# Turning the MLP stage's operands by transposing DMA in place of TensorE transposes

**Profile.** How to read it: one execution, slowest core, us unless ns; L and a number is a source line. 1 busy time by engine, 2 the same in 40 slices (tenths; PEclk the granted TensorE clock), 3 DMA queues, 4 the chain that set the end, 5 groups by cost and what they waited for, 6 DMA issues and landing times.

```text
span 2190.4 us, 28479 instructions
## 1 busy us (share of the span) xinstructions
PE 2030.6 (93%) x10640; PEld 1027.0 (47%) x10640; DVE 1236.5 (56%) x2099; ACT 719.1 (33%) x1003; POOL 539.0 (25%) x416
## 2 busy tenths in 40 slices
PE   7966777598869999999999999999999999999998
PEld 6432333376634444444444444444444444444443
DVE  4877999777962726446372735536272644627242
ACT  1465778665631303122130312213041222303020
POOL 0165888554420201112020211202021110202001
PEclk9997999798979999999999999999999999999999
DMA  6244332389940011010101011010101101010000
GB/s 241 86 171 166 115 115 96 102 236 259 273 151 20 20 58 39 20 39 20 39 20 55 19 43 39 20 39 20 39 20 58 39 20 39 20 39 20 20 20 20
DMA packets 96119, 157.45 MB, mean 72 GB/s; under 512 B 7426, under 2 KB 41730, under 8 KB 95235
## 3 DMA queue, kind: packets, MB, share of 16 engines
q1 hardware_dynamic: 96004, 155.77, 21.7%
HBM read 100.69 MB, written 63.41 MB: 75 GB/s over the span
## 4 chain that ended last, share of the span: by engine, by line
PE 80%; DVE 7%; DMA 4%; issue 4%; ACT 2%; POOL 1%; SPq 1%; DVEq 0%; ACTq 0%; POOLq 0%
PE psum L1557 30%; PE psum L1578 30%; PE psum L1433 9%; DMA arena<-in_x 3%; PE psum L1425 3%; PE psum L1484 2%; PE psum L1396 1%; PE psum L1475 1%; DVE ring L1165 1%; DVE arena L1109 1%; DVE bn L942 1%; PE psum L1493 1%; DVE bn L1117 1%; PE psum L1407 1%; PE psum L1414 1%
## 5 line engine op out<-in xcount | busy, mean ns | idle before, releaser
L1557 PE MATMUL psum<-arena 128*128 128x512 f16 x3072 | 676.8, 380 | 1.6 <-DVE arena L1282 1.5
L1578 PE MATMUL psum<-arena 128*128 128x512 f16 x3072 | 667.3, 380 | 0.0
L815 ACT ACTIVATE arena<-psum,b1p,sc 128x512 f32<-128x512 f32 x256 | 199.2, 778 | 1038.5 <-PE psum L1557 1038.5
L1578 PEld LDWEIGHTS psum<-arena 128*128 128x128 f16 x3072 | 300.8, 98 | 363.7 <-issue 2.2
L1557 PEld LDWEIGHTS psum<-arena 128*128 128x128 f16 x3072 | 300.4, 98 | 352.6 <-issue 5.7
L532 POOL TENSOR_TENSOR va<-va,mhalf 128x4 f32<-128x4 f32 x80 | 90.8, 1138 | 1285.7 <-DVE va L935 1262.7
L1349 DVE SCALAR_TENSOR_TENSOR arena<-psum,sc,arena 128x512 f32<-128x512 f32 x64 | 48.1, 751 | 581.1 <-PE psum L1578 581.1
L1326 DVE SCALAR_TENSOR_TENSOR arena<-arena,sc 128x512 f16<-128x512 f32 x256 | 243.9, 953 | 9.1
L1433 PE MATMUL psum<-m_parts,taps 128*128 128x512 f16 x768 | 183.6, 390 | 69.7 <-DVE taps L1065 69.6
L1323 DVE TENSOR_SCALAR arena<-arena,sc 128x512 f16<-128x512 f32 x256 | 140.2, 548 | 105.7 <-ACT arena L815 105.3
L1433 PE MATMUL psum<-m_parts,arena 128*128 128x512 f16 x768 | 177.9, 383 | 1.4 <-ACT arena L802 1.4
(11 more groups left out here) (161 smaller groups left out, 1850.2 us busy)
## 6 DMA issues: line engine op xcount, KB each, us to landing
arena<-in_x SPq DMA_DIRECT2D x16, 1024.0 KB, 10.3
x_scratch<-arena SPq DMA_DIRECT2D x16, 1024.0 KB, 4.4
taps<-taps_copies SPq DMA_DIRECT2D x64, 256.0 KB, 3.9
y_scratch<-arena SPq DMA_DIRECT2D x32, 512.0 KB, 6.1
arena<-y_scratch SPq DMA_DIRECT2D x15, 1024.0 KB, 7.1
arena<-x_scratch SPq DMA_DIRECT2D x15, 1024.0 KB, 5.5
out<-arena SPq DMA_DIRECT2D x15, 1024.0 KB, 5.1
taps<-taps_copies SPq DMA_DIRECT2D x64, 128.0 KB, 4.1
```

Source lines behind the costliest of these rows:

```text
L815: act.activation(h32[:, hc % 4, :], bank(hc % 2), ACT.Gelu, scale=scale(C_W1), bias=b1p[:, hc:hc + 1])\
L1557: last = pe.matmul(bank(hc % 2), w1_sb[:, a, k, hc * P:(hc + 1) * P], gt[:, b, k, :], start=(n == 0), stop=(n == 3 * KC - 1))
L1578: last = pe.matmul(bank(4 + j % 2), hid[:, a, hc, j * P:(j + 1) * P], w2_sb[:, b, hc, :], start=(n == 0), stop=(n == 3 * HC - 1))
```

**Old kernel.**

- median of 3 runs: 2191.3 us (2189.7 to 2191.79)
- the profiled execution: 2192.15 us, its span 2190.4 us
- TensorE matmul busy: 2030.6 us, 93% of the span
- VectorE, ScalarE, GpSimd busy: 1236.5, 719.1, 539.0 us
- MLP stage, from the first fc1 matmul: 625.62 us to the end of the span

**Computes.**

```python
x = x + 0.5 * ffn(layernorm(x))                 # first half FFN
x = x + attn(layernorm(x))
x = x + 0.5 * ffn(layernorm(x))                 # second half FFN

def ffn(x):                                     # a circulant product: in the end one 512 x 512 matrix
    y = real(ifft(einsum('bnd,do->bno', fft(x), w)))
    return y + bias

def attn(x):
    h = layernorm(x, norm1_w, norm1_b)
    x = x + s4d(h)                              # causal convolution over 2048 steps, per channel, + D * h
    g = layernorm(x, norm2_w, norm2_b)
    g = gelu(g @ fc1_w.T + fc1_b)               # 512 -> 2048
    return x + (g @ fc2_w.T + fc2_b)            # 2048 -> 512
```

**Change tried.** z2 and z3 no longer go through TensorE. ScalarE runs the normalising activation twice per tile: once with an fp16 result into `z2_parts` (or `z3_parts`), which is the high half, and once in fp32 as before. VectorE subtracts the high half from the fp32 value, both in SBUF, with an fp16 result: the low half (`z2_split`, `z3_split`). SP then issues one transposing DMA per tile that turns both halves (128 partitions x 1024 fp16) into `gt` or `z3t`, in SBUF. The new buffers lie on the convolution's `taps`, which is no longer in use.

On SP, `turn_z3(g - 1, ...)` stands in step `g` behind the loads of y and r and ahead of the output store, and so does `turn_z2(g + 1, ...)` behind it, after a wait for the last fc1 block of step `g`. z2 of the first group is issued before the loop, z3 of the last group behind it. TensorE waits at the head of a step for the four transposing DMAs of the group, and ahead of each tile of the second FFN for that of the tile. On VectorE `z3_split` stands in fc1 blocks 1 to 4 and `z2_split` in blocks 11 to 14. `x3` follows behind the last block.

```diff
+        z2_parts = taps_flat[:, 0:GT * 2 * C].rearrange("p (j s c) -> p j s c", j=GT, s=2)
+        z3_parts = taps_flat[:, GT * 2 * C:2 * GT * 2 * C].rearrange("p (j s c) -> p j s c", j=GT, s=2)
...
 @@ SP
+            def turn_z2(g, j):
+                sp.wait_ge(z2_low, 4 * g + j + 1)
+                sp.sem_inc(sp_gate, 1)
+                sp.dma_start_transpose(gt[:, :, :, j * P:(j + 1) * P].rearrange("p s k t -> p (s k) t"),
+                                       z2_parts[:, j, :, :].rearrange("p s c -> p (s c)")).then_inc(gt_turned[j], 16)
+            def turn_z3(g, j):
+                sp.wait_ge(z3_low, 4 * g + j + 1)
...
+                if not is_first(g):
+                    sp.wait_ge(ffn2_psum, 4 * (g - 1) + j + 1)
...
+                sp.dma_start_transpose(z3t[:, j, :, :, :].rearrange("p s k t -> p (s k) t"),
+                                       z3_parts[:, j, :, :].rearrange("p s c -> p (s c)")).then_inc(z3t_turned[j], 16)
+            for j in range(GT):
+                turn_z2(0, j)
             sp.wait_ge(y_stored[BLOCKS - 1][0], 16 * 8)
             def step(g, pair, par):
                 if not is_last(g):
-                    sp.wait_ge(gt_psum, 4 * g + 4)
+                    sp.wait_ge(z2_low, 4 * g + 4)
                     load_y(g + 1)
...
                     load_r(g + 1, 1 - par)
                 if not is_first(g):
+                    for j in range(GT):
+                        turn_z3(g - 1, j)
+                if not is_last(g):
+                    sp.wait_ge(fc1_psum, HC * g + HC)
+                    sp.sem_inc(sp_gate, 1)
+                    for j in range(GT):
+                        turn_z2(g + 1, j)
+                if not is_first(g):
                     sp.wait_ge(x3_ready, 4 * g)
                     sp.dma_start(rows(out, g - 1), x2buf[1 - par]).then_inc(out_stored[1 - par], 16)
             each_group(sp, step)
+            for j in range(GT):
+                turn_z3(GROUPS - 1, j)
 @@ ScalarE
+                if not is_first(g):
+                    act.wait_ge(gt_turned[j], 16 * g)
+                act.activation(z2_parts[:, j, 0, :], y[:, j, :], ACT.Identity,
+                               scale=va[:, 1, j:j + 1], bias=va[:, 2, j:j + 1]).then_inc(z2_high, 1)
+                act.wait_ge(z2_high, 4 * g + j + 1)
                 act.activation(y[:, j, :], y[:, j, :], ACT.Identity,
                                scale=va[:, 1, j:j + 1], bias=va[:, 2, j:j + 1]).then_inc(z2_ready, 1)
-            def g_high(g, j):
...
+                act.activation(z3_parts[:, j, 0, :], x2buf[par][:, j, :], ACT.Identity,
+                               scale=va[:, 4, j:j + 1], bias=va[:, 5, j:j + 1]).then_inc(z3_high, 1)
                 act.activation(z3[:, j, :], x2buf[par][:, j, :], ACT.Identity,
                                scale=va[:, 4, j:j + 1], bias=va[:, 5, j:j + 1]).then_inc(z3_ready, 1)
-            def z3_high(g, j):
...
 @@ VectorE
-            def g_low(g, j):
...
-            def z3_low(g, j):
...
+            def z2_split(g, j):
...
+                dve.tensor_tensor(z2_parts[:, j, 1, :], y[:, j, :], z2_parts[:, j, 0, :], ALU.subtract)\
+                   .then_inc(z2_low, 1)
+            def z3_split(g, j):
...
+                dve.tensor_tensor(z3_parts[:, j, 1, :], z3[:, j, :], z3_parts[:, j, 0, :], ALU.subtract)\
+                   .then_inc(z3_low, 1)
...
-                    if hc in (3, 5, 7, 9) and not is_first(g):
-                        z3_low(g - 1, (hc - 3) // 2)
+                    if 1 <= hc < 5 and not is_first(g):
+                        z3_split(g - 1, hc - 1)
...
+                        if hc >= 11:
+                            for j in ((hc - 11,) if hc < HC - 1 else ()):
+                                z2_split(g + 1, j)
-                for j in range(GT):
-                    if not is_last(g):
-                        g_low(g + 1, j)
-                    if not is_first(g):
+                if not is_first(g):
+                    for j in range(GT):
                         x3(g - 1, j, 1 - par)
 @@ TensorE
-            def turn_z2(g, j):
...
-            def turn_z3(g, j):
...
             def second_ffn(g, j):
-                pe.wait_ge(z3t_high, 4 * g + j + 1)
-                pe.wait_ge(z3t_low, 4 * g + j + 1)
+                pe.wait_ge(z3t_turned[j], 16 * (g + 1))
...
             def step(g, pair, par):
-                pe.wait_ge(gt_high, 4 * g + 4)
-                pe.wait_ge(gt_low, 4 * g + 4)
+                for j in range(GT):
+                    pe.wait_ge(gt_turned[j], 16 * (g + 1))
...
-                    if hc in (3, 5, 7, 9) and not is_first(g):
-                        turn_z3(g - 1, (hc - 3) // 2)
-                for j in range(GT):
-                    if not is_last(g):
-                        turn_z2(g + 1, j)
-                    if not is_first(g):
+                if not is_first(g):
+                    for j in range(GT):
                         second_ffn(g - 1, j)
```

More of the change, by code:

```diff
@@ L244, in build @@
         r_sum, r_ready, z2_ready = sem("r_sum"), sem("r_ready"), sem("z2_ready")
-        gt_psum, gt_high, gt_low = sem("gt_psum"), sem("gt_high"), sem("gt_low")
+        z2_high, z2_low = sem("z2_high"), sem("z2_low")
+        gt_turned = [sem(f"gt_turned{j}") for j in range(GT)]
         fc1_psum, h_ready, h_high, h_low = sem("fc1_psum"), sem("h_ready"), sem("h_high"), sem("h_low")
@@ L249, in build @@
                                                     ("x2_bn", "x2_aggr", "x2_var", "x2_rstd", "x2_coef")]
-        z3_ready, z3t_psum, z3t_high, z3t_low = [sem(n) for n in ("z3_ready", "z3t_psum", "z3t_high", "z3t_low")]
+        z3_ready, z3_high, z3_low = [sem(n) for n in ("z3_ready", "z3_high", "z3_low")]
+        z3t_turned = [sem(f"z3t_turned{j}") for j in range(GT)]
         x2b_ready, ffn2_psum, x3_ready = sem("x2b_ready"), sem("ffn2_psum"), sem("x3_ready")
@@ L829, in _ @@
                 z3_norm(GROUPS - 1, 1, j)
-            for j in range(GT):
-                z3_high(GROUPS - 1, j)
         @block.vector
@@ L1278, in residual @@
                                          op0=ALU.add, op1=ALU.add).then_inc(r_sum, 1)
-            def g_low(g, j):
-                dve.wait_ge(gt_high, 4 * g + j + 1)
-                dve.tensor_tensor(gt[:, 1, :, j * P:(j + 1) * P], bank(2 + j % 2).rearrange("p (k t) -> p k t", k=KC),
-                                  gt[:, 0, :, j * P:(j + 1) * P], ALU.subtract).then_inc(gt_low, 1)
-            def z3_low(g, j):
[L1286 to L1289, removed]
+            def z2_split(g, j):
+                y = first_y if is_first(g) else ybuf
+                dve.wait_ge(z2_high, 4 * g + j + 1)
+                dve.wait_ge(z2_ready, 4 * g + j + 1)
+                dve.tensor_tensor(z2_parts[:, j, 1, :], y[:, j, :], z2_parts[:, j, 0, :], ALU.subtract)\
+                   .then_inc(z2_low, 1)
+            def z3_split(g, j):
+                dve.wait_ge(z3_high, 4 * g + j + 1)
+                dve.wait_ge(z3_ready, 4 * g + j + 1)
+                dve.tensor_tensor(z3_parts[:, j, 1, :], z3[:, j, :], z3_parts[:, j, 0, :], ALU.subtract)\
+                   .then_inc(z3_low, 1)
             def x2_shift(g):
@@ L1358, in _ @@
             x2_shift(GROUPS - 1)
[L1359 to L1363, removed]
+            for j in range(GT):
+                z3_split(GROUPS - 1, j)
+            for j in range(GT):
+                x3(GROUPS - 1, j, 1)
         @block.tensor
@@ L1542, in second_ffn @@
                 ffn(bank(6 + j % 2), z3t[:, j, :, :, :], ffn2_psum)
-            for j in range(GT):
-                turn_z2(0, j)
             pe.wait_ge(w1_loaded, 16 * 8)
             def step(g, pair, par):
-                pe.wait_ge(gt_high, 4 * g + 4)
-                pe.wait_ge(gt_low, 4 * g + 4)
+                for j in range(GT):
+                    pe.wait_ge(gt_turned[j], 16 * (g + 1))
                 for hc in range(HC):
```

21 lines of the change are left out of this document (6 added, 15 removed).

**Forecast.** TensorE, busy all through each step, was taken to bound the kernel: 56.4 us removed, less 6.7 at the start and 4.0 in the tail, net 45.7; 2192.15 - 45.7 - 0.85 = 2145.6 us, range 2135 to 2180.

**Effect.** The edit saved 2.2% of the run time.

The changed kernel takes 2144.63 us (median of 4 runs, 2139.85 to 2146.58); the kernel before took 2191.55 beside it. The ratio is 0.9781, with an interval of 0.9769 to 0.9793: 46.9 us faster. The forecast was 2145.6, with a range of 2135 to 2180. The profiled execution of the changed kernel took 2143.72 us, its span 2141.9, that is 48.5 less than the span before.

The account below looks back on a forecast made before the run.

Parts of the forecast that it names:

- What bounds: MLP loop: TensorE is busy without a hole, 96.73 us a step, so time taken off it shortens the step equally.
- TensorE's eight sets: Eight sets of four transposes per step on TensorE, 0.436 us each, 3.49 us a step, to be removed.
- step 0: First step: without the transposes fc2 follows fc1 at once, with no hole or lower clock; 5.8 us gained.
- ScalarE at no cost: fc1 blocks: a second activation per tile replaces PSUM copies; 2.2 us of the 2.59 per block, costing nothing.
- VectorE: fc1 blocks: SBUF subtracts replace PSUM ones; x3 is through at 44.7 us, wanted at 46.62, so no cost.
- the rival: VectorE becomes late: subtracts stretch beside GpSimd, x3 1.7 us late 15 times, 25.5 us, 2171 us; chance 0.11.
- The transposing DMA: SP's queue: each 256 KB transpose lands 6.1 us after issue (bounds 2.0 to 11.4), four in flight at once.
- the sign of some 6 us: Sign that the forecast is right: transposes landing some 6 us after issue.
- All deadlines: Within steps: z3 wanted 41.44 to 49.2 us after fc1 starts, z2 51.8 after fc1 ends; both hidden.
- Start and tail: First fc1 and last second FFN: nothing covers the transposes; 6.7 us lost at the start, 4.0 in the tail.
- One at a time: Rival, short form: each transpose waits for the one before; start loses 20.7, tail 12.0, 2167.6 us; chance 0.11.
- The slower rival: Transposes one at a time and long, above 9.1 us each; 2297 us at 11.4 us each; chance 0.15.

Follow-up runs that it names:

- the run above: Changed kernel with each transposing DMA issued on SP only after the one before it of its set has landed: 2149.5 us, 0.9807.
- eight times: Changed kernel with seven more transposing DMAs of the same shape ahead of each z2 and z3 transpose of steps 1 to 15: 2272.71 us, 1.037.
- run 12: No run label: 12 counts matmuls. The run meant is the changed kernel with seven more transposes ahead of each z3 transpose alone: 2209.37 us, 1.0078.

**Why the prediction was right.**

**What bounds.** Right. The step fell by exactly TensorE's eight sets, to 93.24, and each half of the change gave its half. Steps 1 to 15 gave 50.06 us of the forecast 50.6, step 0 5.8 of 5.8.

**ScalarE at no cost.** Right: 29.7 us more busy time, none of it in the chain of a step.

**VectorE.** Right, and narrowly so: `x3` through at 45.0 us where 44.7 was worked out, with 1.6 us of slack left where 1.9 was given. The 1.76 us in the timeline above is the stretching that the rival is about (GpSimd's add of the half bias runs from 1003.00 for 1.82 us), but in the steps it fell on `mixed` and not on the subtracts, 0.68 us each. Where nothing stands between the subtracts they were met: in the tail all four took 1.75 to 1.79 us, at the start the first two 1.75. The run with six more subtracts shows that the slack was no more than that.

**The transposing DMA.** The mechanism was right, the size twice too large: landing in 3.1 us where 6.1 was taken from the y store, so that the sign of some 6 us did not come. The piece count on which that choice rested was right: (142594 - 7426) / 128 = 1056 packets under 512 bytes for each transpose (7426 were there before), against the 1024 assumed. What failed is that the time should go with the count of pieces alone: at nearly equal counts the y store moves twice the bytes and takes nearly twice as long. The nearer rows were two of equal bytes, 2.0 us for the output and 3.9 for the loads of taps on the page of before; but the taps going out, with as many bytes, took 11.4, so bytes alone don't settle it either. SP's 1.25 us for an issue stood at 1.43 in the sum. All deadlines were met, by 24 us and more, so within the steps the error cost nothing.

**Start and tail.** Right in sign, too large by 1.1 and 2.3 us, for the same reason. At the start errors met in part: the landing was 3.0 us shorter, but the last issue 0.9 later (626.4 instead of 625.5; 0.36 are the later r sums, and the first two subtracts took 1.75 us beside GpSimd) and the low clock behind the longer idle time cost 1.49 where 0.7 was assumed. In the tail the first issue came at 2122.50, and its landing, 3.12 us later, set the start of the FFN.

The net was 45.7 on the forecast's side and 48.5 by the spans, 46.9 by the medians; executions of one kernel differ by 2 to 7 us. That the forecast of 2145.6 comes within 1 us of the median is luck to that extent; the term that carries it, 56 us of TensorE's time, is not.

**The rivals.** "One at a time" is shown false by the chain at the start (the last is issued at 626.43, 1.4 us behind the one before it, which is in flight still, and lands 3.2 us later), and would cost little if it were true: 4.9 us in the run above. The slower rival needed landings above 9.1 us in a row; they are at 3.1. The Trainium skill, VectorE: DVE Perf Modes, section The three transpose paths, with its 1309 ns for a block, spoke for it, if eight blocks take eight times as long. Here eight blocks in one DMA land in 3.1 us, 390 ns a block with all that goes with an issue, so that estimate is not borne out; what one block alone takes no run shows. The Trainium skill, Advanced Engine Details and Errata, section X-Bar Transpose (TRN2), that transposing DMAs are as fast as regular ones, is borne out for the time to land, 3.1 us against 2.0 for the plain output of the same 256 KB and 3.8 for the plain loads of taps of that size on the page of the changed kernel. With the engines full it is not: they moved 180 to 211 GB/s with the transposes and the step's other transfers (eight times), 1.46 us for 256 KB, and 362 GB/s with the plain loads behind the changed kernel's wait at the start.

**What to carry to other kernels.**

Where the chain shows one engine with no hole in a step, each microsecond taken off it is gained (here 50.06 of 50.6) until something else comes late, and the work may go to a path that is much slower in itself, as long as its slack, worked out from the order on the engines that it is moved to, is longer than its landing. At the two ends of a pipeline there is no cover: leave the first and the last piece on the fast engine (some 6 us here), and keep that engine running while it waits (3 to 4 more). For an operation that the trace does not show, don't choose one row by equal pieces: here rows of equal bytes were nearer, with one far off, so keep both as bounds and see whether the sum hangs on the choice. Compare starts in two traces from the last common work, not from the clock of the span.

**What the runs showed of the hardware that was not expected.**

- A transposing DMA of 256 KB from SBUF to SBUF keeps SP for some 1.23 us, in 1056 packets, lands in 3.1 us, and takes 1.5 us of all 16 DMA engines; a plain load in the same timeline (eight times, at 1023.67) kept SP for 0.41.
- A hole in TensorE can cost more than its length: behind holes of 3.4 and 3.6 us the granted clock was 0.64 and 0.65, and the tiles there took 7.04 us for 24 matmuls (5.34 at the full clock) and 4.17 for 12 (2.75). Behind a hole of 3.05 us in the next step of the same run 12 took 2.76, and behind one of 2.33 us in another run the clock was 0.53.
- Code can cost time by its mere length or place. Twelve more instructions in VectorE's loop put holes of some 6 us behind its jump, with 25 packets on an instruction queue that moves none in the changed kernel from 990 to 1930 us. 44 matmuls written out ahead of TensorE's loop, and no part of it, put holes of 2.1 to 2.4 us behind its jump, with no such packets to show. The profile names no releaser for either ("issue"); the cause of the second stays open.
